# Attention fix-up of a graph kernel: rows gathered three pairs ahead and turned two ahead, denominators folded into the gather, deviations ahead of evictions in the final fix-up

## The diff under test

The denominators' reciprocals go to `alpha` instead of `rden`, and the pass that multiplied all of `val` by them is dropped: the gather of each pair multiplies instead of copying. The multiply of the last head by its weights moves from GpSimd to VectorE. The wait for the last stores of the first loop stands in front of the first scan that writes over a stored buffer. In the attention fix-up VectorE gathers three pairs ahead, TensorE turns two ahead, the turned rows have three buffers, and the output buffers `hd2` move out of `alpha`. In the final fix-up ScalarE issues the deviations in front of the evictions.

```diff
--- before.py
+++ after.py
@@ -134,8 +134,11 @@
         prod = sb("prod", [P, 2, DM])
         o3 = sb("o3", [P, 2, 2 * DM])
         xg = sb("xg", [P, U, GN])
-        alpha_row = alpha[:, :, :].rearrange("p h t -> p (h t)")
-        hd2 = [alpha_row[:, 2 * D * i:2 * D * (i + 1)] for i in range(3)]             + [ring_b[:, 2:4, :].rearrange("p a f -> p (a f)")]
+        hd_own = sb("hd_own", [P, 2 * D])
+        oT_own = sb("oT_own", [P, P])
+        oT = [ring_b[:, 0, :], ring_b[:, 1, :], oT_own[:, :]]
+        hd2 = [ring_a[:, 0:2, :].rearrange("p a f -> p (a f)"), ring_a[:, 2:4, :].rearrange("p a f -> p (a f)"),
+               ring_b[:, 2:4, :].rearrange("p a f -> p (a f)"), hd_own[:, :]]
         stats_b = sb("stats_b", [P, U, 2, 3])
         lv_b = sb("lv_b", [P, U, 2])
         rs_b = sb("rs_b", [P, U, 2])
...
@@ -459,11 +462,6 @@
                     .then_inc(ring["xd_in"][u], 16)
 
 
-            gp.wait_ge(S["sc_act"], 2)
-            vh = val[:, H - 1, :, :]
-            gp.tensor_tensor(vh, vh, alpha[:, H - 1, :].rearrange("p (a t) -> p a t", a=1).to_broadcast([P, C, T]),
-                             ALU.mult).then_inc(S["sc_pool"], 1)
-
             for q in range(U):
                 gp.wait_ge(ring["h_st"][q], last)
 
...
@@ -482,6 +480,8 @@
             gp.wait_ge(S["t_a"], T)
 
             gp.wait_ge(S["mm_b1"], T2)
+            for q in range(U):
+                gp.wait_ge(ring["hd_st"][q], 16 * uses(T2, q))
 
             for k in range(T + GL):
                 if k < T:
...
@@ -582,7 +582,7 @@
                     o = pd_bank[:, j % 2, i, 0:2 * D + 1]
                     pe.matmul(o, ones3[:, :], bias3[:, 0:2 * D + 1], start=True, stop=False)
                     pe.matmul(o, xdT_all[:, 2 * j + i, :], w_sx[:, :], start=False, stop=False)
-                    mm = pe.matmul(o, ring_b[:, j % 2, :], r_o[:, i, :], start=False, stop=True)
+                    mm = pe.matmul(o, oT[j % 3], r_o[:, i, :], start=False, stop=True)
                 mm.then_inc(S["mm_b1"], 1)
 
             def d2_turn(g):
...
@@ -608,12 +608,13 @@
                                    w1_sb[:, :], start=False, stop=i == NJ - 1)
                 mm.then_inc(S["mm_d2"], 1)
 
-            for s in range(T2 + 1):
-                if s < T2:
-                    b1_turn(s)
-                if s > 0:
-                    b1_product(s - 1)
-                if s % 2 == 0 and s < T2:
+            b1_turn(0)
+            b1_turn(1)
+            for s in range(T2):
+                b1_product(s)
+                if s + 2 < T2:
+                    b1_turn(s + 2)
+                if s % 2 == 0:
                     d2_turn(s // 2)
                     if s > 0:
                         d2_product(s // 2 - 1)
...
@@ -756,9 +757,9 @@
 
             def b1_evict(k):
                 act.wait_ge(S["t_b1"], k + 1)
-                if k > 1:
-                    act.wait_ge(S["mm_b1"], k - 1)
-                act.activation(ring_b[:, k % 2, :], pt[:, 1, 0:P], ACT.Copy).then_inc(S["oT_b1"], 1)
+                if k > 2:
+                    act.wait_ge(S["mm_b1"], k - 2)
+                act.activation(oT[k % 3], pt[:, 1, 0:P], ACT.Copy).then_inc(S["oT_b1"], 1)
 
             def b1_gate(j):
                 act.wait_ge(S["mm_b1"], j + 1)
...
@@ -800,15 +801,17 @@
                         S["bn_d2"], S["lv_d2"], S["rs_d2"], g)
 
             act.wait_ge(S["sc"], 6)
-            for s in range(T2 + 4):
+            b1_evict(0)
+            b1_evict(1)
+            for s in range(T2 + 3):
                 if s < T2:
-                    b1_evict(s)
+                    b1_gate(s)
+                if s + 2 < T2:
+                    b1_evict(s + 2)
+                if 0 <= s - 3:
+                    b1_rows(s - 3)
                 if 0 <= s - 1 < T2:
-                    b1_gate(s - 1)
-                if 0 <= s - 4:
-                    b1_rows(s - 4)
-                if 0 <= s - 2 < T2:
-                    j = s - 2
+                    j = s - 1
                     inv_std(act, stats_b[:, j % U, :, 2], 1.0 / D, lv_b[:, j % U, :], rs_b[:, j % U, :],
                             S["bn_b1"], S["lv_b1"], S["rs_b1"], j)
                 g = s // 2
...
@@ -830,6 +833,10 @@
                     d2_spread(g - 2)
 
             for k in range(T4 + 3):
+                if k >= 3:
+                    j = k - 3
+                    inv_std(act, stats[:, j % U, :, :, 2], 1.0 / D, lv[:, j % U, :, :], rs[:, j % U, :, :],
+                            S["bn_c"], S["lv_c"], S["rs_c"], j)
                 if k < T4:
                     u = k % 2
                     act.wait_ge(S["t_c"], k + 1)
...
@@ -837,10 +844,6 @@
                         act.wait_ge(S["mm_c"], k - 1)
                     act.activation(xgT[:, u, :], pd_bank[:, u, 0, :], ACT.Copy)
                     act.activation(xgT[:, 2 + u, :], pd_bank[:, u, 1, :], ACT.Copy).then_inc(S["tc_c"], 1)
-                if k >= 3:
-                    j = k - 3
-                    inv_std(act, stats[:, j % U, :, :, 2], 1.0 / D, lv[:, j % U, :, :], rs[:, j % U, :, :],
-                            S["bn_c"], S["lv_c"], S["rs_c"], j)
 
 
         @block.vector
...
@@ -1001,8 +1004,6 @@
             dve.wait_ge(S["v_a"], T)
             dve.wait_ge(S["na_d1"], T)
             dve.wait_ge(S["al_a"], T)
-            for q in range(U):
-                dve.wait_ge(ring["h_st"][q], last)
             for h in range(H):
                 ins = dve.tensor_tensor_scan(rmax[:, h, 1:T + 1], far[:, :], alpha[:, h, :], -FAR, ALU.add, ALU.max)
             link(ins)
...
@@ -1028,19 +1029,19 @@
                 .then_inc(S["sc"], 1)
 
             dve.wait_ge(S["sc_act"], 1)
+            for q in range(U):
+                dve.wait_ge(ring["h_st"][q], last)
             for h in range(H):
                 dve.tensor_tensor_scan(cdec[:, h, :], decay[:, h, :], ones_t[:, :], 1.0, ALU.mult, ALU.mult)
             dve.wait_ge(S["sc_act"], 2)
             for h in range(H):
                 dve.tensor_tensor_scan(rden[:, h, :], decay[:, h, :], alpha[:, h, :], 0.0, ALU.mult, ALU.add)
-            for h in range(H - 1):
+            for h in range(H):
                 vh = val[:, h, :, :]
                 ins = dve.tensor_tensor(vh, vh, alpha[:, h, :].rearrange("p (a t) -> p a t", a=1)
                                         .to_broadcast([P, C, T]), ALU.mult)
             link(ins)
             for h in range(H):
-                if h == H - 1:
-                    dve.wait_ge(S["sc_pool"], 1)
                 for c in range(C):
                     ins = dve.tensor_tensor_scan(val[:, h, c, :], decay[:, h, :], val[:, h, c, :], 0.0, ALU.mult, ALU.add)
             link(ins)
...
@@ -1060,18 +1061,12 @@
                 ins = dve.scalar_tensor_tensor(out=rden[:, h, :], in0=cdec[:, h, :], scalar=carn[:, DM + h:DM + h + 1],
                                                in1=rden[:, h, :], op0=ALU.mult, op1=ALU.add)
             link(ins)
-            dve.reciprocal(rden[:, :, :], rden[:, :, :])
-
+            dve.reciprocal(alpha[:, :, :], rden[:, :, :])
             for h in range(H):
                 for c in range(C):
                     ins = dve.scalar_tensor_tensor(out=val[:, h, c, :], in0=cdec[:, h, :],
                                                    scalar=carn[:, h * C + c:h * C + c + 1], in1=val[:, h, c, :],
                                                    op0=ALU.mult, op1=ALU.add)
-            link(ins)
-            for h in range(H):
-                vh = val[:, h, :, :]
-                ins = dve.tensor_tensor(vh, vh, rden[:, h, :].rearrange("p (a t) -> p a t", a=1)
-                                        .to_broadcast([P, C, T]), ALU.mult)
             ins.then_inc(S["sc"], 1)
             dve.wait_ge(S["sc"], 6)
 
...
@@ -1080,8 +1075,10 @@
             def b1_gather_o(k):
                 if k > 1:
                     dve.wait_ge(S["t_b1"], k - 1)
-                dve.tensor_copy(o3[:, k % 2, :].rearrange("p (i h c) -> p h c i", i=2, h=H),
-                                val[:, :, :, 2 * k:2 * k + 2]).then_inc(S["os_b1"], 1)
+                dve.tensor_tensor(o3[:, k % 2, :].rearrange("p (i h c) -> p h c i", i=2, h=H),
+                                  val[:, :, :, 2 * k:2 * k + 2],
+                                  alpha[:, :, 2 * k:2 * k + 2].rearrange("p h (a i) -> p h a i", a=1)
+                                  .to_broadcast([P, H, C, 2]), ALU.mult).then_inc(S["os_b1"], 1)
 
             def b1_mix(j):
                 ju = j % U
...
@@ -1147,13 +1144,15 @@
                 dve.wait_ge(S["u_d2"], j + 1)
                 pair_stats(j % U, NJ // 2).then_inc(S["bn_d2"], 1)
 
-            for s in range(T2 + 3):
-                if s < T2:
-                    b1_gather_o(s)
-                if 0 <= s - 2 < T2:
-                    b1_mix(s - 2)
-                if 0 <= s - 3:
-                    b1_rows(s - 3)
+            for s in range(3):
+                b1_gather_o(s)
```

(9 more changed lines are left out.)

## The program it belongs to

```python
# layer 0: attention over the edges of one target, 4 heads x 16 channels
xm = x @ W_n2m;  e = edge_attr @ W_edge
q, k, v = (xm @ W_q + b_q), (xm @ W_k + b_k), (xm @ W_v + b_v)      # (n, H, C)
ee = (e @ W_e)
alpha = sum(q[dst] * (k[src] + ee), -1) / sqrt(C)
alpha = segment_softmax(alpha, dst)                # exp(alpha - max) / sum of it, by target
out = segment_sum((v[src] + ee) * alpha, dst)
x_r = xm @ W_skip + b_skip
beta = sigmoid(concat([out, x_r, out - x_r]) @ W_beta)
x = layernorm(x + (beta * x_r + (1 - beta) * out) @ W_m2n)
# layer 1: graph convolution
agg = segment_sum((x @ w2)[src] * edge_weight, dst)
x = layernorm(x + relu(x @ w1 + agg + b))
```

## The kernel as it stood

| | |
|---|---|
| median of 3 runs | 1721.25 us (1716.63 to 1726.47) |
| the profiled execution, time / span | 1719.82 us / 1718.2 us |
| PE / VectorE (DVE) / ScalarE (ACT) / GpSimd (POOL) busy | 69% / 78% / 71% / 61% of the span |
| chain that ended last, by engine | ACT 30%, DVE 19%, issue 15%, POOL 11%, PE 11%, DMA 7% |
| POOL out_z L505 (final scatters) in that chain | 11% |

### Its profile

The page is one execution under the profiler, slowest core; times in us unless marked ns, Lnnn a source line. Parts: engine busy times, 40 slices in busy tenths (PEclk is TensorE's granted clock), DMA queues, the critical chain, the costliest instruction groups (busy, mean ns, idle before and its releaser), DMA issues.

```text
span 1718.2 us, 35751 instructions
## 1 busy us (share of the span) xinstructions
PE 1193.9 (69%) x8398; PEld 1037.7 (60%) x8398; DVE 1339.1 (78%) x4876; ACT 1227.9 (71%) x4224; POOL 1041.2 (61%) x1183
## 2 busy tenths in 40 slices
PE   0677777777777777102999999778888886766772
PEld 0666666666666666002777777666666665656672
DVE  2677777777777777798888888789999997666663
ACT  0688888888888889300889989789999996222231
POOL 0655555555555554100666666678888884777776
PEclk9999999999999999655999999999999998898886
DMA  4788888988888888750455555599999993333331
GB/s 142 246 290 287 286 288 287 291 279 289 285 289 283 295 286 292 240 176 0 135 167 167 165 166 166 162 299 291 288 289 294 291 297 122 93 95 102 93 95 44
DMA packets 210063, 371.55 MB, mean 216 GB/s; under 512 B 36724, under 2 KB 67805, under 8 KB 208919
## 3 DMA queue, kind: packets, MB, share of 16 engines
q1 hardware_dynamic: 120822, 200.52, 37.8%
q10 hardware_dynamic: 57739, 108.12, 16.9%
q0 software_dynamic: 31360, 61.17, 12.6%
HBM read 231.39 MB, written 161.37 MB: 229 GB/s over the span
## 4 chain that ended last, share of the span: by engine, by line
ACT 30%; DVE 19%; issue 15%; POOL 11%; PE 11%; DMA 7%; ACTq 5%; SPq 1%; DVEq 0%; POOLq 0%
POOL out_z L505 11%; ACT hout L707 9%; ACT scan_buf L707 9%; ACTq L266 3%; DVE stats L948 3%; ACT em L668 3%; DVE hpre L1134 3%; PE pd L585 3%; PE pd L584 3%; DMA scan_buf<-in_xT 2%; ACT scan_buf L786 2%; ACT lv L739 2%; DVE val L1045 2%; DVE scan_buf L1098 2%; DMA out_z<-hout 2%
## 5 line engine op out<-in xcount | busy, mean ns | idle before, releaser
L454 POOL DMA_INDIRECT ring_a<-in_x,gidx x196 | 184.9, 943 | 247.9 <-PE pt L545 203.7
L948 DVE BATCH_NORM_STATS2 stats<-hpre 128x6 f32<-128x256 f32 x882 | 333.5, 419 | 0.1
L707 ACT ACTIVATE hout<-hpre,nb,rs 128x128 f32<-128x128 f32 x686 | 292.4, 481 | 6.3 <-DVE hout L958 6.1
L707 ACT ACTIVATE scan_buf<-hpre,nb,rs 128x128 f32<-128x128 f32 x686 | 291.9, 480 | 1.4 <-DVE scan_buf L958 1.3
L476 POOL DMA_INDIRECT h_tab<-alpha,sidx x148 | 149.3, 1009 | 170.1 <-ACT alpha L778 130.7
L986 DVE SCALAR_TENSOR_TENSOR hpre<-pd,beta,xg 128x128 f32<-128x128 f32 x784 | 220.8, 345 | 25.2
L533 PE MATMUL pk<-b_kvq,pair 128*128 128x192 f32 x392 | 116.6, 380 | 170.4 <-ACT big L726 170.1
L554 PE MATMUL pd<-w_sx,scan_buf 128*128 128x129 f32 x1568 | 230.6, 276 | 0.0
L457 POOL DMA_INDIRECT ring_b<-in_x,gidx x196 | 184.8, 943 | 60.6 <-issue 60.6
L490 POOL DMA_INDIRECT big<-h_tab,gidx x196 | 190.8, 974 | 34.9 <-POOL big L496 29.8
L607 PEld LDWEIGHTS pk<-w_sb,scan_buf 128*128 128x128 f32 x1568 | 207.9, 193 | 6.8
(11 more groups left out here) (188 smaller groups left out, 3352.4 us busy)
## 6 DMA issues: line engine op xcount, KB each, us to landing
xg<-in_x SPq DMA_DIRECT2D x196, 256.0 KB, 5.2
scan_buf<-in_xT SPq DMA_DIRECT2D x196, 256.0 KB
val<-h_tab SPq DMA_DIRECT2D x139, 256.0 KB, 4.7
h_tab<-hout ACTq DMA_DIRECT2D x98, 256.0 KB
h_tab<-scan_buf ACTq DMA_DIRECT2D x98, 256.0 KB
out_z<-hout ACTq DMA_DIRECT2D x98, 256.0 KB
out_z<-scan_buf ACTq DMA_DIRECT2D x98, 256.0 KB
h_two<-h_tab SPq DMA_DIRECT2D x57, 256.0 KB, 9.2
```

The lines of the kernel that those rows point to most:

```text
L454: gp.indirect_dma_start(out=ring_a[:, u, :], out_offset=None, in_=x[:, :], in_offset=bass.IndirectOffsetOnAxis(ap=gidx[:, k, 0:1], axis=0))\
L707: ins = act.activation(hout[ju][:, i * D:(i + 1) * D], hpre[:, ju, i * D:(i + 1) * D], ACT.Identity, bias=nb_of(ju, i), scale=rs_of(ju, i))
L948: ins = dve.bn_stats(stats[:, ju, i, :, :].rearrange("p j s -> p (j s)"), two)
```

## Forecast, written ahead of the run

The kernel was taken as a row of stages, each with its own limit; 19.4 us in the softmax stage, 12 in the attention fix-up and 2 in the last, together about 33, give 1721 - 33 = 1688 us, range 1674 to 1702.

## Measured

The kernel now needs 2.5% less time.

The changed kernel takes 1675.6 us (median of 8 runs, 1674.15 to 1679.4), the kernel before 1719.66 us (8 runs, 1716.63 to 1726.47): a ratio of 0.9745, 95% interval 0.9728 to 0.9761. The profiled execution has a span of 1678.3 us, 39.9 us shorter than before.

What follows compares the result with a forecast made beforehand.

Steps and rivals of the forecast that it cites:

- The softmax stage: Between first loop and attention fix-up, VectorE works almost alone; four terms, 2.9 + 6.5 - 3.4 + 13.4, save 19.4 us.
- the scans start as soon as ScalarE's last row is done: Softmax stage: the wait for the last stores moves, leaving only ScalarE's last normalised rows to wait for; about 2.9 us saved.
- VectorE no longer stands still beside GpSimd's multiply: Softmax stage: without GpSimd's multiply, four scans of 8.48 us take 1.94 us; about 6.5 us saved.
- one multiply more on VectorE: Softmax stage: taking the multiply from GpSimd costs a fourth VectorE multiply of 3.4 us.
- no divisions: Softmax stage: the four divisions by the denominators vanish; 13.4 us saved.
- The attention fix-up: Three engines work in step; gathering three ahead takes away TensorE's waits; 12 us booked.
- 14 us as ceiling: Attention fix-up: the most that can be won is TensorE's idle 5% of 302 us, 14 us.
- VectorE's late gather: Attention fix-up: TensorE waits each time for a gather VectorE issues late; gathering three ahead removes that; 12 us booked.
- The denominators in the gather: Attention fix-up: the gather becomes a two-input multiply, 0.1 us more for each of 98, held by VectorE's idle 14%.
- The final fix-up: Last stage: GpSimd scatters set the end, so only its start counts; an earlier first deviation saves 2 us.
- The way to a slower kernel: Attention fix-up: multiply 0.35 us above the copy, VectorE bounds, adding 30 us, about 1730 us; chance of slower 0.02.

## Afterwards

### Why the prediction was right, and where it was short

The kernel got 44 us faster by the medians (1719.66 to 1675.6 us, ratio 0.9745), 39.9 us by the profiled executions. The main cause is two gains of about equal size: the softmax stage, VectorE nearly alone, fell from 106.5 to 87.0 us, and the attention fix-up, where VectorE's gathers and ScalarE's evictions no longer keep TensorE waiting, from 302.6 to 281.8 us. Forecast were 1688 us and a range of 1674 to 1702 us. The time lies in the range, but only 1.6 us above its low end, so that it was caught at all is in part luck: it is 12.4 us below the forecast, and 8.7 us of that are one term, the attention fix-up.

**The softmax stage: right in mechanism and size.** Forecast were 19.4 us out of four terms: the scans start as soon as ScalarE's last row is done, VectorE no longer stands still beside GpSimd's multiply, one multiply more on VectorE, no divisions. The trace gives 2.8 + 6.5 - 3.3 + 13.4 = 19.4 us. Three of the terms were also run: with the multiply put back on GpSimd the four scans took 8.48 us again instead of 1.94, VectorE had one multiply less, and the stage grew by 3.2 us; with the divisions put back it grew by 13.5 us. The earlier start of the scans was not tried alone; it stands on the two traces. The Trainium skill says in SBUF — State Buffer, section Who interferes with whom, that a VectorE instruction with two SBUF inputs contends with a GpSimd instruction that reads SBUF, and calls the port pair that the two engines share an exclusive lock. The traces agree: GpSimd's 6.80 us cost the scans 6.5 us.

**The attention fix-up: the mechanism right in its larger part, the size wrong.** Forecast were 12 us, with 14 us as ceiling; the stretch got 20.7 us shorter. The step that failed took TensorE's idle time by the busy column (13 us of 280) for all that could be won. Matmuls overlap: the trace before shows the first matmul of a product as 0.27 us long, while the next starts 0.11 us behind it, so a TensorE that waits a little each round still looks busy. With only the gather moved earlier TensorE showed 248.64 us busy of 250, and the round of two steps took 5.90 us; with the pairs' eviction moved as well it showed 249.38 us, and the round took 5.72 us. The starts of its matmuls do give the size, and did so before the change: two products of 1.96 us, two turns of 0.11 us and a layer 1 group of 1.55 us are 5.69 us a round, 279 us for 49 rounds against the 302.6 us that the stretch took, which is a ceiling of 24 us. The Trainium skill says in Perfetto Trace Analysis, section Identifying the Most-Contended Engine, that matmul busy time is a bad measure of how close TensorE is to its limit, and names the busy share of weight loads as a better one. This case agrees in direction: in 250 us the loads were busy 195.84 us before and 213.53 us after, 9% more, where matmul busy time rose 4.5% and 8% more rounds fitted in (7 rounds in 43.04 us before, 6.15 us each; 8 in 45.61 us after, 5.70 us each). The share of the loads gives no ceiling by itself, though: it was 78% before and 85% after, when nothing was left to win from waits, and to take the missing 22% of 302.6 us for idle time would have promised 66 us.

**Who held TensorE: half seen.** The prediction named VectorE's late gather alone, and said that TensorE waits for it each time. By the list of waits it was about every second time: 40 of some 81 turns in 250 us. With the whole order put back the fix-up took 306.6 us; with only the gather two pairs earlier 290.4 us; with the eviction of the turned rows moved right behind the gate on ScalarE as well 282.1 us, against 281.8 us for the full change. So the gather gave 16.2 us and that eviction, which freed the buffer for the next turn, 8.3 us. What is left of the new order, the layer 1 work one product later on all three engines, gave 0.3 us, which is not told from nothing. TensorE's turns already stood one product ahead before; what moved in its list is the layer 1 group, past one product. That move is needed only because the change moves ScalarE's layer 1 work too: with ScalarE's new order and TensorE's old one the fix-up took 308.6 us, as TensorE then waited 17.1 us in 250 for the layer 1 evictions. The third buffer of the turned rows did nothing either, by the code: each eviction now stands behind a gate, and the gate waits for the same product that would have freed the second of two buffers. No run left it out of the new order.

**The denominators in the gather: right.** The gather rose from 268 to 373 ns (medians), as the estimate of 0.1 us had it, and cost nothing, since TensorE bounds the new fix-up: with copy and divisions put back the fix-up took 281.1 us. With the old order and the multiply in the gather it took 4.0 us more than before the change, so the multiply was free only by the new order, as far as that run can say, which had the other new parts too.

**The final fix-up: small, and not settled.** Forecast were 2 us for an earlier first deviation. The start became 1.2 us shorter, and its chain no longer passes the deviation. But in six further runs, each with another part of the change put back and all with that order, the same start took 14.6 to 15.9 us against 16.7 us before, so the gain is 0.8 to 2.1 us, and it was not tried alone. The scatters behind it are GpSimd's and took 260.4 to 263.4 us in all traces, the 262.0 us of before among them: their 1.6 us are spread, and so are the first loop's 2.0 us the other way (698.1 to 702.5 us in the traces).

**The way to a slower kernel** that the prediction named, a gather 0.35 us dearer than the copy beside GpSimd's scatters so that VectorE bounds the fix-up and adds 30 us, did not come: the gather was 0.105 us dearer. It was also priced too high. VectorE was busy 86% of 302 us, 260 us; 98 times 0.35 us make that about 294 us (an estimate from busy times), which is still less than the 302.6 us that the stretch took.

### What to carry to other kernels

How much is to be won on TensorE is read from the starts of its pieces, where one follows the other without a wait, and not from matmul busy time: here 13 us of 280 looked idle, and 20.7 us of 302.6 were won. In a loop over several in-order engines, look for the small eviction or copy that frees a buffer for the next turn and issue it first in its step; and when the steps of one engine are shifted, check each list of work in it, since moving ScalarE's layer 1 evictions with the rest cost 18 us while TensorE's list stood. An element-wise pass over a large tile can be folded into a per-step copy for nothing where another engine bounds the loop, but probably not where that copy is on the chain.

### What the runs showed of the hardware that was not expected

A wait of TensorE can be missing from the list of waits altogether: in the run with only the gather earlier no wait of TensorE was listed in 250 us, and yet one turn in two cost 0.33 us instead of 0.11. The matmul in front of it is shown as ending at 906.57 us and the turn as starting at 906.59 us, so almost nothing looks idle. The whole fix-up was 8.6 us longer than in the kernel after.

That GpSimd's multiply (6.80 us, 128x3136) holds up VectorE was foreseen; how it shows was not. VectorE was not idle by the trace: the third of four scans, started 0.14 us behind it, is shown as 7.08 us long, and the others as 0.53 to 0.57 us. The split, meant to save VectorE a multiply of 3.4 us, cost 3.2 us more than doing all four on VectorE.
